# Layer-0 attention: order of the work by groups of four heads instead of by batches

## What was changed

The 16 groups of four heads (4 batches x 4 key heads) become one sequence, G = 0 to 15. A group has 15 units. During group G, in its first three heads, the units of group G + 1 run, five to a head; in the fourth head its maxima are turned. The weighting of group G - 1 runs beside them, and group G - 2 is turned back and mixed. A batch's `turn_mixed`, `project_out` and `add_x` run in head 7 of the next batch, and its layer norm in heads 8 and 10. The next batch's projections go to heads 2, 3 and 6 (the first to the end of the batch before), its stacks to heads 8 to 11. `x`, `v_tile` and `v_win` have three buffers, `ntopT` two (by group), and `project_out` writes to the TB banks. `held` keeps for each TB bank the semaphore and value that free it. Core of the diff:

```diff
-            def unit(c, v):
-                i, heads = UNITS[v]
-                if v < 2:
-                    pe.wait_ge(ev_act, NST // 2 * (c + 1))
-                    pe.wait_ge(ev_dve, NST // 2 * (c + 1))
-                else:
-                    pe.wait_ge(maxed, U * c + v - 1)
+            def unit(G, v):
+                c, (i, heads), n = G // A_KV, unit_of(G, v), bank_of(v)
+                if v == 0:
+                    pe.wait_ge(ev_act, NST // 2 * c + G % A_KV + 2)
+                    pe.wait_ge(ev_dve, NST // 2 * c + G % A_KV + 2)
+                pe.wait_ge(*held[n])
...
+                held[n] = (maxed, U * G + v + 1)
...
+            def slot(b, h):
+                G, j, c = A_KV * b + h // 4, h % 4, b + 1
+                ahead = c < BATCH
+                units = j < 3 and G + 1 < GROUPS
+                score(b, h, 0)
+                if units:
+                    unit(G + 1, STEP * j)
+                    unit(G + 1, STEP * j + 1)
+                if h == 7 and b:
+                    turn_mixed(b - 1)
+                score(b, h, 1)
+                if units:
+                    unit(G + 1, STEP * j + 2)
+                    unit(G + 1, STEP * j + 3)
+                if j == 3 and G + 1 < GROUPS:
+                    turn_tops(G + 1)
+                if G:
+                    weigh(G - 1, j)
+                if units:
+                    unit(G + 1, STEP * j + 4)
+                if j == 1 and G >= 2:
+                    turn_back(G - 2)
+                if h == 7 and b:
+                    project_out(b - 1)
+                if ahead:
+                    if h in PROJECT_AT:
+                        project(c, PROJECT_AT[h])
+                    for n in STACKS_AT.get(h, ()):
+                        turn_stack(c, n)
+                if b + 2 < BATCH:
+                    if h == 14:
+                        turn_x(b + 2)
+                    if h == 15:
+                        project(b + 2, 0)
 
             turn_x(0)
             for t in range(NT):
                 project(0, t)
-            for n in range(NST):
+            for n in range(4):
                 turn_stack(0, n)
-            for v in range(U):
-                unit(0, v)
+            for j in range(3):
+                for v in range(STEP * j, STEP * (j + 1)):
+                    unit(0, v)
+                if j < 2:
+                    turn_stack(0, 4 + 2 * j)
+                    turn_stack(0, 5 + 2 * j)
             turn_tops(0)
+            for n in (8, 9):
+                turn_stack(0, n)
+            turn_x(1)
+            project(1, 0)
...
-                turn_mixed(b)
-                project_out(b)
+                    slot(b, h)
+            weigh(GROUPS - 1, 0)
+            turn_back(GROUPS - 2)
+            for part in range(1, NT):
+                weigh(GROUPS - 1, part)
+            turn_back(GROUPS - 1)
+            turn_mixed(BATCH - 1)
+            project_out(BATCH - 1)
...
+            def slot(b, h):
...
+                if j == 0 and G >= 2:
+                    keep_out(G - 2, 0)
+                if units:
+                    find_top(G + 1, STEP * j)
+                    find_top(G + 1, STEP * j + 1)
+                if j == 0 and G >= 2:
+                    keep_out(G - 2, 1)
+                if j == 3 and G + 1 < GROUPS:
+                    split_tops(G + 1)
+                if turned is not None:
+                    split_high(c, turned)
+                if h == 8 and b:
+                    measure(b - 1)
+                if h == 10 and b:
+                    normalise(b - 1)
+                if units:
+                    find_top(G + 1, STEP * j + 2)
+                    find_top(G + 1, STEP * j + 3)
+                if turned is not None:
+                    split_low(c, turned)
+                if units:
+                    find_top(G + 1, STEP * j + 4)
+                if j == 1 and G >= 2:
+                    mix(G - 2)
+                if h == 7 and b:
+                    add_x(b - 1)
```

More of the change, by code:

```diff
@@ L63, in constants @@
     out["c_kmask"] = in_bf16(np.stack([causal.T, first.T, later.T, later.T, later.T], 1))
[L64 to L67, removed]
+    sel = np.zeros((QUARTER, G_HEADS, P))
+    for h in range(G_HEADS):
+        sel[3 * h:3 * h + 3, h, :] = 1.0
+    out["c_sel"] = in_bf16(sel)
     return out
@@ L122, in layer0_attention @@
         ident_in, qkv_in, rope_in = sem("ident_in"), sem("qkv_in"), sem("rope_in")
-        x_in = [sem(f"x_in{n}") for n in range(2)]
+        x_in = [sem(f"x_in{n}") for n in range(3)]
         roped = sem("roped")
@@ L132, in layer0_attention, with unit_of, bank_of @@
         var_ready, rstd_ready, ln_done, stored, ones = sem("var_ready"), sem("rstd_ready"), sem("ln_done"), sem("stored"), sem("ones")
[L133 to L136, removed]
+        GROUPS = BATCH * A_KV
+        U, STEP = 15, 5
         NST = A_ROT // 2
+        PROJECT_AT = {2: 1, 3: 2, 6: 3}
+        STACKS_AT = {8: (0, 1, 2), 9: (3, 4), 10: (5, 6, 7), 11: (8, 9)}
+        def unit_of(G, v):
+            h0 = G_HEADS * (G % A_KV)
+            if v == 0:
+                return 0, range(h0, h0 + 4)
+            if v < 3:
+                return 1, range(h0 + 2 * (v - 1), h0 + 2 * v)
+            return (v - 3) // 4 + 2, range(h0 + (v - 3) % 4, h0 + (v - 3) % 4 + 1)
+        def bank_of(v):
+            return v % STEP % 2
         x_b = d["L0_attn_x"].rearrange("b (t p) c -> b p t c", p=P)
@@ L232, in unit, with turn_tops @@
                 last.then_inc(scored, 1)
-            def turn_tops(c):
-                pe.wait_ge(nsplit, c + 1)
+                held[n] = (maxed, U * G + v + 1)
+            def turn_tops(G):
+                pe.wait_ge(nsplit, G + 1)
+                pe.wait_ge(*held[0])
                 pe.sem_inc(carrier_pe)
[L237 to L240, removed]
+                for t in range(NT):
+                    last = nc.tensor.transpose(TBh[0][:, t * P:(t + 1) * P], nparts[:, t, :, :].rearrange("p r n -> p (r n)"), identb[:])
                 last.then_inc(nturned, 1)
+                held[0] = (nT_ready, G + 1)
             def score(b, h, u):
-                g = h // 4
+                g, G = h // 4, A_KV * b + h // 4
                 qh, kg = qS[:, b % 2, h, :], kS[:, b % 2, g, :]
@@ L247, in score @@
                     pe.wait_ge(expd, 2 * A_HEADS * b + 2 * h + u - 1)
-                if h == 0 and u == 0:
-                    pe.wait_ge(nT_ready, b + 1)
+                if h % 4 == 0 and u == 0:
+                    pe.wait_ge(nT_ready, G + 1)
                 a0, a1 = AB[u][:, 0, :], AB[u][:, 1, :]
-                lo, hi = slice(0, 3 * A_HEADS), slice(H_ROWS, H_ROWS + 3 * A_HEADS)
+                r = [slice(QUARTER * n, QUARTER * (n + 1)) for n in range(4)]
                 if u == 0:
-                    nc.tensor.matmul(a0, sel[lo, h, :], ntopT[lo, 1, :], start=True, stop=False)
-                    nc.tensor.matmul(a1[:, 0:256], sel[hi, h, :], ntopT[hi, 0, 256:512], start=True, stop=False)
-                    nc.tensor.matmul(a1[:, 256:384], sel[hi, h, :], ntopT[hi, 0, 384:512], start=False, stop=False)
+                    nc.tensor.matmul(a0, sel[r[0], h % 4, :], ntopT[r[0], G % 2, :], start=True, stop=False)
+                    nc.tensor.matmul(a1[:, 0:256], sel[r[1], h % 4, :], ntopT[r[1], G % 2, 256:512], start=True, stop=False)
+                    nc.tensor.matmul(a1[:, 256:384], sel[r[1], h % 4, :], ntopT[r[1], G % 2, 384:512], start=False, stop=False)
                     for i in range(NT):
@@ L306, in project_out @@
                 pe.wait_ge(oT_ready, CK * (b + 1))
[L307 to L311, removed]
+                for n in range(2):
+                    pe.wait_ge(*held[1 - n])
+                    for t in (2 * n, 2 * n + 1):
+                        for k in range(CK):
+                            last = nc.tensor.matmul(TB[1 - n][:, t % 2 * C:t % 2 * C + C], mixedT[:, k, t * P:(t + 1) * P],
+                                                    w_o[:, k, :], start=k == 0, stop=k == CK - 1)
+                    last.then_inc(o_proj, 1)
+                    held[1 - n] = (resid, 2 * b + n + 1)
+            def slot(b, h):
[14 more added lines that the diff above has]
+                    turn_tops(G + 1)
+                if G:
+                    weigh(G - 1, j)
[15 more added lines that the diff above has]
+                        project(b + 2, 0)
             turn_x(0)
@@ L365, in _ @@
-                weigh(b, A_KV - 1, 0)
-                if ahead:
-                    pe.wait_ge(maxed, U * c + 42)
-                pe.wait_ge(normed, A_KV * b + 2)
-                turn_back(b, 2)
-                for part in range(1, NT):
-                    weigh(b, A_KV - 1, part)
-                pe.wait_ge(normed, A_KV * b + 3)
-                if ahead:
-                    for v in range(42, 52):
-                        unit(c, v)
-                    pe.wait_ge(maxed, U * c + 52)
-                turn_back(b, 3)
```

(138 more changed lines are left out.)

254 lines of the change are left out of this document (82 added, 172 removed).

## What the kernel has to compute

```python
causal = tk[None, :] <= tq[:, None]
i_blk = tq // w * w                      # w = 32
k_start = jnp.maximum(0, i_blk - w // 2)
upper = tq - (i_blk - k_start)
local = (tk[None, :] >= k_start[:, None]) & (tk[None, :] <= upper[:, None])
...
p_g = jax.nn.softmax(jnp.where(causal, scores, neg), axis=-1)
p_l = jax.nn.softmax(jnp.where(local, scores, neg), axis=-1)
out = 0.5 * (jnp.einsum('bhqk,bhkd->bhqd', p_g, v) + jnp.einsum('bhqk,bhkd->bhqd', p_l, v))
return out.transpose(0, 2, 1, 3).reshape(B, T, C) @ wo
...
x = _layernorm(x + _L0_attn_ref(x, L0_attn_wq, L0_attn_wk, L0_attn_wv, L0_attn_wo), axis=-1)
```

## The kernel as it stood

| what | value |
|---|---|
| time, median of 3 runs | 1827.52 us (1825.85 to 1831.01) |
| span of the profiled execution | 1822.0 us |
| TensorE busy | 1488.5 us, 82% of the span |
| VectorE busy | 1058.4 us, 58% |
| ScalarE busy | 661.9 us, 36% |
| GpSimd busy | 644.2 us, 35% |

### Its profile

How to read it: one execution, slowest core, us unless ns; L and a number is a source line. 1 busy time by engine, 2 the same in 40 slices (tenths; PEclk the granted TensorE clock), 3 DMA queues, 4 the chain that set the end, 5 groups by cost and what they waited for, 6 DMA issues and landing times. The chain is left out here.

```text
span 1822.0 us, 27598 instructions
## 1 busy us (share of the span) xinstructions
PE 1488.5 (82%) x10524; PEld 1004.0 (55%) x10524; DVE 1058.4 (58%) x2370; ACT 661.9 (36%) x1308; POOL 644.2 (35%) x1037
## 2 busy tenths in 40 slices
PE   5787787787869997867699899999999986787782
PEld 3353554544436664433467666676666776555661
DVE  4756556556223544468577777777777752255552
ACT  3062161351423221554254454544545432132112
POOL 3020020110000000012686667876778664110443
PEclk8999899899898998989799999999999986698897
DMA  2000000100002201251213442234422323321355
GB/s 57 1 1 1 24 2 1 47 2 1 13 16 67 74 24 37 79 123 42 60 24 64 82 82 42 53 70 82 82 44 51 65 47 70 113 81 47 92 124 137
DMA packets 222421, 96.63 MB, mean 53 GB/s; under 512 B 165833, under 2 KB 210930, under 8 KB 222290
## 3 DMA queue, kind: packets, MB, share of 16 engines
q1 hardware_dynamic: 216914, 82.29, 19.3%
q0 software_dynamic: 5376, 12.59, 2.8%
HBM read 63.15 MB, written 31.69 MB: 52 GB/s over the span
## 5 line engine op out<-in xcount | busy, mean ns | idle before, releaser
L1822 DVE SCALAR_TENSOR_TENSOR carried_x<-d_prep,k_cw,carried_x 128x511 f32<-128x511 f32 (+2 forms) x288 | 214.6, 746 | 23.6 <-ACT carried_x L1672 16.7
L1798 POOL TENSOR_TENSOR d_blk<-d_blk,k_small 64x30 f32<-64x30 f32 (+4 forms) x360 | 201.2, 559 | 28.2
L1476 PE MATMUL d_prep<-k_hT,k_w 128*128 128x512 f32 x384 | 189.1, 616 | 15.6 <-DVE carried_x L1822 5.2
L1794 POOL TENSOR_TENSOR k_small<-d_blk 64x30 f32<-64x30 f32 (+4 forms) x360 | 191.9, 533 | 27.3
L439 ACT ACTIVATE a_probs<-a_acc 128x896 f32<-128x896 f32 x128 | 117.1, 918 | 173.7 <-PE a_acc L264 107.9
L538 DVE TENSOR_REDUCE a_top<-a_turn 128x4 f32<-128x512 f32 (+3 forms) x240 | 147.7, 652 | 49.0 <-PE a_turn L226 40.4
L1507 PE MATMUL d_prep<-d_kq 128*128 128x256 f32 x384 | 103.1, 408 | 48.1 <-DVE d_AT L1865 25.8
L486 POOL TENSOR_TENSOR a_rstd<-a_rstd,a_mhalf 128x4 f32<-128x4 f32 x4 | 4.1, 1027 | 366.8 <-DVE a_rstd L590 366.8
L1507 PEld LDWEIGHTS d_prep<-d_kq 128*128 128x128 f32 x384 | 68.7, 196 | 84.2 <-DVE d_AT L1865 38.4
L1672 ACT ACTIVATE carried_x<-d_prep,k_cw 128x512 f32<-128x512 f32 x96 | 66.0, 687 | 125.5 <-PE d_prep L1476 125.2
L1476 PEld LDWEIGHTS d_prep<-k_hT,k_w 128*128 128x128 f32 x384 | 68.3, 197 | 76.9 <-issue 52.8
(11 more groups left out here) (352 smaller groups left out, 3355.2 us busy)
## 6 DMA issues: line engine op xcount, KB each, us to landing
d_alpha<-mid_alpha SPq DMA_DIRECT2D x48, 256.0 KB, 4.2
mid_x<-carried_x POOLq DMA_DIRECT2D x8, 512.0 KB, 3.4
carried_x<-mid_x SPq DMA_DIRECT2D x8, 512.0 KB, 3.9
mid_gate<-p_gate SPq DMA_DIRECT2D x4, 768.0 KB, 3.4
mid_v<-k_wide SPq DMA_DIRECT2D x4, 768.0 KB, 3.6
d_v_h<-mid_v SPq DMA_DIRECT2D x12, 256.0 KB, 6.7
d_gate_h<-mid_gate SPq DMA_DIRECT2D x12, 256.0 KB, 5.3
mid_a_blk<-d_AT SPq DMA_DIRECT2D x48, 64.0 KB, 2.5
```

What stands on the lines that cost most here:

```text
L1476: last = nc.tensor.matmul(PB[f % 2][:], w[:, n % 2, i, k, :], hT[:, k, b * T:(b + 1) * T], start=k == 0, stop=k == CK - 1)
L1794: nc.gpsimd.tensor_tensor(pr, blk[:, 0:t, t:t + 1].broadcast_to([lanes, t, m]), blk[:, t:t + 1, t + 1:BLK].broadcast_to([lanes, t, m]), AL ...
L1798: nc.gpsimd.tensor_tensor(blk[:, 0:t, t + 1:BLK], blk[:, 0:t, t + 1:BLK], pr, ALU.subtract).then_inc(subst, 1)
L1822: ins = nc.vector.scalar_tensor_tensor(dst, PB[f % 2][:, 0:T - j], cw[:, n % 2, f % 2, TAPS - 1 - j:TAPS - j], dst, ALU.mult, ALU.add)
```

## Expected

The prediction took TensorE's badly dealt work to hold the attention stage, with about 133 us idle in 550 us. Savings of 95 us less 29 us added left 66 us off the 1,822 us span: 1762 us, range 1738 to 1790 us.

## Measured

Faster: a run takes 3.4% less time than it did.

| what | before | after |
|---|---|---|
| median | 1829.26 us (1825.85 to 1831.75, 4 runs) | 1767.4 us (1764.51 to 1770.66, 4 runs) |
| ratio after to before | | 0.9658, 95% interval 0.9641 to 0.9675 |
| span of the profiled execution | 1822.0 us | 1764.4 us |

The account below looks back on a forecast made before the run.

Parts of the forecast that it names:

- That TensorE's idle time is what could be had: Attention stage: TensorE is busy 417 of its first 550 us, so about 133 us are idle, the work being badly dealt.
- About 20 us ahead of the first head: Before the first head, where batch 0's sixty units ran alone at VectorE's pace: about 20 us saved by leaving 15 there.
- About 25 us in each of three batches, 75 in all: Three batch ends and middles: about 25 us saved from each, by less TensorE idleness and a higher clock.
- The clock of 1.0 for 0.7 at the batch ends: Batch ends: TensorE's granted clock would be 1.0 in place of 0.7, within the about 25 us for each.
- 45 units in the last batch, 20 us plus 6 us of waits and 3 us for more transposes: Last batch, before without units: 45 units at 0.45 us each (20 us), 6 us waits, 3 us transposes; 29 us added.
- The way to the other side: In-order queues, slots chaining three engines on two PSUM banks: 64 heads stalling 1.1 us more each give 1833 us; slower 0.03.
- The sum: Whole kernel: 95 us saved and 29 us added leave 66 us; stage end near 482 us, kernel 1762 us.

## Looking back

### Why the prediction was right

It said 1762 us, in a range of 1738 to 1790 us, and 0.94 for faster. The kernel took 1767.4 us, against 1829.26 us before.

**The main cause.** TensorE bounds the attention stage, and before the change it idled for 131.6 us of 545 us: while the first batch's units ran in rows at VectorE's pace, and at each batch end in a chain of waits for the split maxima, the mixed heads, the turned output and x. The change deals the units two, two and one between the score and weighting matmuls of three heads in four, turns the maxima and the outputs four heads at a time, and moves the output chain into the next batch. That cut the idle time to 90.4 us (of 488 us) and the busy time from 413.5 to 398.0 us. One batch in the middle, with 60 units in every kernel, shows the parts, from ScalarE's copy of its turned maxima to the copy of the next batch's (busy times include the unused matmuls):

| kernel | stretch, us | TensorE busy | idle | granted clock |
|---|---|---|---|---|
| before | 130.1 | 102.3 | 27.8 | 0.93 |
| before, with unused matmuls in the idle times of the batch ends | 126.0 | 106.1 | 20.0 | 0.99 |
| before, with a third buffer for x | 124.7 | 99.8 | 24.9 | 0.95 |
| before, with the output chain moved and the third buffer | 121.7 | 99.3 | 22.4 | 0.95 |
| the change | 108.2 | 94.9 | 13.3 | 0.98 |
| the change, the five units of a head in a row | 123.1 | 104.3 | 18.8 | 0.94 |

The moved chain with its buffer gives 8.4 of the 21.9 us. The other 13.5 us are left for the order of the work by groups of four heads and the dealing of the units together. That is worked out by difference: no kernel had this order with the output chain left at the batch ends. What is measured directly is how much the order inside a head decides. With the five units of a head in a row, and all else of the change kept, the kernel took 1806.5 us, 39 us more. Waits for row maxima themselves fell little, from 12.0 to 9.3 us in this stretch.

**That TensorE's idle time is what could be had: right.** 41 us of the 57 us saved in the trace are its idle time.

**About 20 us ahead of the first head: right in size.** It came 18.1 us earlier, at 65.9 in place of 84.0 us. Missing from the sum was that the same stretch fell to a clock of 0.72 from 0.90. What that costs was not found: with TensorE's 9.6 us wait there filled by unused matmuls, the clock still fell to 0.50 later, and the kernel took 1761.1 us, a difference that the intervals don't separate.

**About 25 us in each of three batches, 75 in all: mechanism right, size too large.** The stretches got 20.4, 21.9 and 21.9 us shorter, 64.2 us in all; this is the term that was mis-sized, by 11 us. The first of the three also sheds work that moves to the end, one group's weighting and two turnings back: by the busy times of their lines about 4.6 us (47.7 + 26.1 us over 16 groups) and 2 us (17.1 us over 16, twice). TensorE still idles for 13.3 us of the 108.2 us in the table. It waits for maxima at the turning back too, where a block waits for the unit just before it on the same PSUM bank: 11.4 us in 13 places over all batches, against 4.3 us in 6 before.

**The clock of 1.0 for 0.7 at the batch ends as part of this: right.** Unused matmuls put into the idle times of the old batch ends, with the order of the work as it was, raised the clock of such a stretch from 0.75 to 0.95 and saved 13.4 us (1816.7 us), of which the trace of the attention shows 9.1 us. This much of the 64 us can be clock. The rest is not, as the stretch in the table takes 126.0 us at a clock of 0.99 there, and 108.2 us at 0.98 after the change. The Trainium skill, in "TensorE: Matmul & The Clock Gate", section "Part 1: The HAM clock gate", says that the engine's default is the slow level and that activity releases it; by that rule filled gaps keep the clock, and the trace agrees at the batch ends.

**The wait for x: not named in the prediction.** The third buffer of x alone saves 11.0 us (1819.2 us). A list of waits restricted to the stretch between the heads would have shown it: 8.4 us in two places.

**45 units in the last batch, 20 us plus 6 us of waits and 3 us for more transposes: right.** The last stretch got 25.7 us longer. With those units and their maxima left out it was 22.4 us shorter again, 16.3 us of it busy and 6.1 us idle time of TensorE, and the kernel took 1740.1 us. So the shift of units from the front (18.1 us less) into the last batch gives nothing by itself; the gain is made in the batches between.

**The way to the other side, in-order queues that stall each head by 1.1 us more: not met as the kernel stands,** and the kernel with five units in a row shows how near it is. There the 45 heads with units lose 39 us, 0.9 us each. (The prediction put this case at 1833 us; 64 heads at 1.1 us on top of 1762 us are 1832 us.)

**The sum.** In the trace it nets 56.6 us against the 66 us forecast: 1.9 us less in front and 10.8 us less in the batches, with 3.3 us less added at the end. The medians are 61.9 us apart, and part of the nearness to 1762 us is their scatter, as the four runs of the kernel before span 5.9 us.

### What to carry to other kernels

When an in-order engine shares two PSUM banks with a reader whose pace is slower per piece, deal that work one piece per bank between blocks of other work; a third piece in a row waits for the reader. Count the work at the full price in any stage where the engine was already nearly solid: moving 45 units into such a stage cost 22 us in the trace, more than the 18 us that taking them out of the front brought. Look at all waits that the same producer releases, and not at one line: here the wait for maxima between the first and the last head fell by 13 us in its largest line and by 6 us in all, as part of it moved to other lines. And look at the buffer behind each load: a load that may start only when the last reader of its buffer is done shows as a short wait just where everything else waits too.

### What the runs showed of the hardware

Filling idle time with unused matmuls made a kernel faster by 13.4 us. The granted clock of 1.0 (2.4 GHz) against 0.5 (1.2 GHz) was thus worth having at these batch ends even at the price of work that is thrown away.

In front, the clock fell while TensorE was idle from 21.5 to 31.0 us: it was 0.72 from 24 to 28 us and 0.50 from 28 to 32 us. It was still at 0.50 from 44 to 52 us, where the records show TensorE busy for 6.7 of 8 us. But the level behind such a wait is not the same in every execution. The kernel without the last batch's units has the same front and the same wait, up to 31.00 us, and got 1.00 from 40 to 44 us:

```profile
28.00:32.00 4.00, 0.99 (x10) 0.50 0.00 0
...
40.00:44.00 4.00, 2.34 (x23) 1.00 0.01 2
```

With the wait filled it stood at 1.00 up to 32 us, and was back at 0.50 by 44 us. So filling one long gap was not enough. There a shorter wait of 2.5 us was left, and behind it came two blocks of 16 transposes with a gap of 0.7 us between them; the slow level returned in that stretch (timeline of TensorE with the wait filled; a block's us can overlap):

```profile
31.36 1.05 PE L224 MATMUL a_turn<-a_identb,a_stack 128*128 128x128 bf16 x16 [2.50 <-ACT a_stack L421]
33.08 1.79 PE L224 MATMUL a_turn<-a_identb,a_stack 128*128 128x128 bf16 x16 [0.67 <-ACT a_kS L427]
```

The same 16 transposes take 1.05 us at the fast level and 1.79 to 1.89 us at the slow one. The Trainium skill, in "TensorE: Matmul & The Clock Gate", section "Part 4: PE-mode transpose", says that a transpose does not count as busy for the clock in the way that a matmul does. That would fit this stretch, but no run here separates the transposes from the gaps around them, and the execution that reached 1.00 at 40 us had the same two blocks of transposes before it.
